# Splitting an attention matrix before its transpose, and transposing it by DMA instead of on TensorE

## The chip, the cores and the metric

The kernel runs on one core of one Trainium2 chip. The metric is the device time of one execution in microseconds; a kernel's time is the median of its runs. Times inside the program are counted from the first instruction of the profiled execution.

## What is computed

The reference takes 128 graphs of 64 nodes with 384 features and runs two residual blocks on them. Cut to what matters:

```python
h = maximum(layernorm(x), 0); x = x + attention(h, adj)       # 12 heads, scores masked by adj, softmax
h = maximum(layernorm(x), 0); x = x + two_layers(h, adj)
# one of the two layers, for each graph:
u = h @ h.T / sqrt(D);  delta = softmax(u) * adj
attn = delta / (sum(delta, -1) + 1e-10)                       # 64 x 64 for each graph
ctx = (attn * upper) @ (h @ wl.T + bl) + diag(attn) * (h @ ws.T + bs) + (attn * lower) @ (h @ wr.T + br)
h = relu(layernorm(ctx) * g + beta)
```

The change is about `attn` of the two layers: how its part above and its part below the diagonal reach TensorE, for the product that gives `ctx`.

## The kernel before

A unit is four graphs, 256 rows, held as two tiles of 128 partitions; there are 32 units. Products that need more than 16-bit precision are made of 16-bit halves: each factor is split into a high half and a low half (the rest), and three products are added. The kernel is a pipeline written out by hand: each engine has its own `body(i)`, and in round i unit i is in the first block's attention ("A"), unit i-1 in the first layer ("E") and unit i-2 in the second layer ("F"). Rounds -2 to 3 and the last ones are unrolled, rounds 4 to 29 are a loop, and `ends()` is a separate order for the last two rounds of TensorE, VectorE, ScalarE and GpSimd. Engines follow their own list strictly in order; semaphores join them, and `wait_bank` makes TensorE wait until the last reader of a PSUM bank is done (tables `FILLS`, `BANKS`, `LAG`, `ENDS`).

The attention matrix of the two layers goes through these steps in a round. The first layer of unit i-1 and the second layer of unit i-2 share them, as four tiles of 128 rows ("joint" tiles; the first and the last time there are two):

- TensorE's `similarity` gives u, ScalarE's `similarity_exp` its exponential, GpSimd's `weigh_adjacency` (L948, L954) the product with the adjacency and then three masked copies in `ea`: above, below and on the diagonal.
- VectorE's `attention_sums` (L1138 to L1144) gives the reciprocal of the row sums, `rden`; `attention_diagonal` (L1150, L1152) the diagonal.
- ScalarE's `attention_scale` (L754) writes `attn` = `ea` * `rden` in 32 bits, 128 columns for each tile: above beside below.
- TensorE's `flip_attention` (L517) transposes the four tiles into PSUM bank 7, in 32 bits against an identity.
- ScalarE's `attention_hi` (L766) copies the bank into the 16-bit high half of `aT`; VectorE's `attention_lo` (L1158) subtracts that from the bank and writes the low half.
- TensorE's `context` (L532) multiplies `aT` with the weighted features `d_half`; `add_same` (L1194) on VectorE adds the diagonal's part.

The other work that the prediction speaks of: `weigh_sides` and `weigh_self` on TensorE (L498, L470) make the weighted features, VectorE's `weigh_full` (L1185) adds the bias out of PSUM (`d_full`, and `c_E` or `c_F` for the diagonal's part), ScalarE (L728) and GpSimd's `weigh_lo` (L963) split them. `mask` (L1230, L1233) on VectorE prepares the next unit's additive mask in `madd`. `attend` (L573) on TensorE, L1306 and L1308 on VectorE (tile `o`, which lies in `hT_full`) and L1057 on GpSimd end the first block's attention and give `x_res`; from it come the statistics of the second norm (L1120), and much later GpSimd's L1001 begins the next unit's residual. `output` (L1241, L1245) on VectorE makes the finished unit's `y`. SyncE issues nearly all DMAs; four times a round it issues a transposing DMA (`hT_A`, `hT_E`, and two for `pT`), each of which turns twelve 128 x 128 blocks of 16 bits.

VectorE's order in the loop, where the change moves it:

```python
weigh_full("DF", "F", 1, uF, 1, (1, 2))
attention_diagonal(v)
mask(i + 1)
weigh_full("DE", "E", 0, uE, 1, (0,))
attention_lo(v)
```

Of the kernel before, what the change touches and what calls it, by code (L numbers as in the profile page):

```python
# [24 lines left out]
ALU = mybir.AluOpType  # L25
# [6 lines left out]
N = 64  # L32
# [25 lines left out]
def wround(r, which):  # L58
# [14 lines left out]
BANKS = {  # L73
    "QK": (0, 1, 2), "V": (3, 6), "TF": (7, 0), "DE": (1, 4, 0, 0, 5, 2), "S": (5, 2, 3, 6), "U": (7,),
    "DF": (1, 4, 5, 2, 3, 6), "A": (7,), "O": (1, 4), "CF": (3, 6), "CE": (4, 7),
}
PER = {}
for _fill in FILLS:
# [3 lines left out]
       "DE": 1, "CE": 1, "TF": 2, "DF": 2, "CF": 2,  # L82
       "U": 1, "A": 1}

# [10 lines left out]
    "u_exp": 1, "d_hiE": 4, "d_hiF": 4,  # L95
    "attn": 1, "a_hi": 1, "exp0": 2, "p_hi": 2,

# [14 lines left out]
def build(nc, x, adj, weights, cols, rows, biases, beta, out):  # L112
    U = x.shape[0] // UG
    ctx = ExitStack()
    with ctx:  # L115
# [121 lines left out]
        def is_last(u):  # L237
# [4 lines left out]
        ENDS = (  # L242
            [("TF", 0, M), ("TF", 1, M), ("U", 0, L)] + [("DE", k, L) for k in range(5)] + [("A", 0, L), ("DE", 5, L)]
            + [("CE", 0, L), ("CE", 1, L)] + [("DF", k, M) for k in range(3)] + [("TF", 0, L), ("TF", 1, L)]
            + [("DF", k, M) for k in range(3, 6)] + [("U", 0, U), ("DF", 0, L), ("DF", 1, L), ("CF", 0, M), ("CF", 1, M)]
            + [("DF", 2, L), ("A", 0, U)] + [("DF", k, L) for k in range(3, 6)] + [("CF", 0, L), ("CF", 1, L)]
        )
# [18 lines left out]
        def wait_bank(pe, i, g, k):  # L266

            mine = BANK_OF[g, k]
            if isinstance(i, int) and (g, k, i - LAG[g]) in ENDS:
                before = [(pg, pk, L - LAG[pg]) for pg, pk in FILLS] + ENDS[:ENDS.index((g, k, i - LAG[g]))]  # L270
                pg, pk, u = [f for f in before if BANK_OF[f[0], f[1]] == mine][-1]
                name, k_read = last_read(pg, pk)
                pe.wait_ge(sem[name], due(name, u, k_read))
                return
            at = FILLS.index((g, k))
            earlier_fills = [(f, 0) for f in reversed(FILLS[:at])]
            for back in (1, 2, 3):
                earlier_fills += [(f, back) for f in reversed(FILLS)]
            for (pg, pk), back in earlier_fills:
                u = i - back - LAG[pg]  # L280
                if BANK_OF[pg, pk] == mine and (joint_live(u) if pg in "UA" else live(u)):
                    name, k_read = last_read(pg, pk)
                    pe.wait_ge(sem[name], due(name, u, k_read))
                    return

        def last_read(g, k):
# [3 lines left out]
                "O": ("o_ready", k + 1), "TF": ("tF_hi", 2 + k),  # L290
                "U": ("u_exp", 1), "A": ("a_lo", 1),
                "D" + g[1:]: (("hs" + g[1:], k // 3 + 1) if k % 3 == 2
# [25 lines left out]
        def _(sp):  # L318
# [29 lines left out]
            def turn_first_layer(uE):  # L348
                if live(uE - 1):
# [21 lines left out]
            def body(i):  # L371
# [42 lines left out]
                if live(i):  # L414
# [3 lines left out]
                    for t in range(T):  # L418
# [26 lines left out]
        def _(pe):  # L445
# [66 lines left out]

            def flip_attention(i, v):
                wait_bank(pe, i, "A", 0)
                pe.wait_ge(sem["attn"], due("attn", v))
                for tile in joint_tiles(v):
                    last = nc.tensor.transpose(ps("A", 0)[:, tile * P:(tile + 1) * P],  # L517
                                               attn[:, tile, :, :].rearrange("p x j -> p (x j)"), ident[:, :])
                last.then_inc(filled["A"], 1)

            def context(i, g, stage_, u, v, slot):
                pe.wait_ge(sem["a_lo"], due("a_lo", v))
                for t in range(T):
# [5 lines left out]
                    for n, (ah, dh) in enumerate(((1, 0), (0, 1), (0, 0))):  # L529
                        for gr in range(G):  # L530
                            own = slice(gr * N, (gr + 1) * N)
                            last = nc.tensor.matmul(ps(g, t)[own, 0:D], aT[:, ah, slot + t, own], d_half[stage_][:, t, gr, dh, :],  # L532
                                                    start=(n == 0), stop=(n == 2))
# [44 lines left out]
            def body(i):  # L578
# [66 lines left out]
            def ends():  # L645
# [10 lines left out]
                weigh_sides(L + 1, "DE", "E", 0, 1, range(G))  # L656
                flip_attention(L + 1, L)
                weigh_self(L + 1, "DE", "E", 0, 1)
# [11 lines left out]
                weigh_self(L + 2, "DF", "F", 1, 0)  # L670
                flip_attention(U + 1, U)
                weigh_sides(L + 2, "DF", "F", 1, 1, range(G))
# [7 lines left out]
        def _(act):  # L680
# [65 lines left out]

            def attention_scale(v):
# [10 lines left out]
            def attention_hi(v):  # L758

                act.wait_ge(filled["A"], nth("A", v, 0))  # L760
                if live(v - 1):
                    if live(v - 2):
                        act.wait_ge(filled["CF"], nth("CF", v - 2, 1))
                    act.wait_ge(filled["CE"], nth("CE", v - 1, 1))
                span = joint_span(v)
                nc.scalar.copy(aT[:, 0, span, :], ps("A", 0)[:, span.start * P:span.stop * P]  # L766
                               .rearrange("p (t i) -> p t i", i=P)).then_inc(sem["a_hi"], 1)

# [41 lines left out]
            def body(i):  # L810
# [39 lines left out]
                if joint_live(v):  # L850
                    attention_scale(v)
                if live(uF):
                    weigh_hi("F", uF, 1)
                if joint_live(v):
                    attention_hi(v)
                if live(uE):
# [11 lines left out]
            def ends():  # L868
# [7 lines left out]
                weigh_hi("E", L, 1, (0,))  # L876
                attention_scale(L)
                weigh_hi("E", L, 1, (1,))
                attention_hi(L)
                weigh_hi("F", M, 0)  # L880
# [4 lines left out]
                weigh_hi("F", L, 0)  # L885
                attention_scale(U)
                attention_hi(U)
# [7 lines left out]
        def _(pool):  # L895
# [46 lines left out]
            def weigh_adjacency(v):  # L942
# [7 lines left out]
                if joint_live(v - 1):  # L950
                    pool.wait_ge(sem["attn"], due("attn", v - 1))
                    pool.wait_ge(sem["diag_sum"], due("diag_sum", v - 1))
# [150 lines left out]
        def _(dve):  # L1103
# [51 lines left out]
            def attention_lo(v):  # L1155
                dve.wait_ge(sem["a_hi"], due("a_hi", v))
                span = joint_span(v)
# [90 lines left out]
            def body(i):  # L1248
# [49 lines left out]
                if joint_live(v):  # L1298
                    attention_lo(v)
                if live(u0):  # L1300
# [27 lines left out]
            def ends():  # L1328
# [4 lines left out]
                attention_sums(L)  # L1333
                weigh_full("DE", "E", 0, L, 1, (0,))
                attention_diagonal(L)
                weigh_full("DE", "E", 0, L, 1, (1,))
                attention_lo(L)
                weigh_full("DE", "E", 0, L, 1, (2,))
# [8 lines left out]
                attention_sums(U)  # L1347
                weigh_full("DF", "F", 1, L, 0, (2,))
                attention_diagonal(U)
                attention_lo(U)  # L1350
                weigh_full("DF", "F", 1, L, 1, range(2))
# [33 lines left out]
```

## Time and profile before

| what | value |
|---|---|
| median of 3 runs (lowest to highest) | 1237.02 us (1235.78 to 1241.05) |
| the profiled execution's own time | 1236.09 us |
| its span, first to last instruction | 1234.5 us |
| mean granted TensorE clock | 0.981 |
| TensorE busy | 1157.0 us, 94% of the span |
| GpSimd busy | 1027.7 us, 83% |
| VectorE busy | 925.3 us, 75% |
| ScalarE busy | 732.9 us, 59% |
| DMA engines, queue of SyncE | 52.4% of 16 engines' span |

In the profile the engines are PE (TensorE's matmuls) and PEld (its weight loads), DVE (VectorE), ACT (ScalarE), POOL (GpSimd) and SP (SyncE). A line such as L517 is a line of the kernel. Busy shares are means over the whole span; what an engine is worth in a round is read from the timeline of that round.

### The profile page before, as it was taken

What the parts mean: (1) busy time and instruction counts of PE and PEld (TensorE: products, weight loads), DVE (VectorE), ACT (ScalarE), POOL (GpSimd) and SP (SyncE); (2) the same over time, 40 slices, a digit from 0 to 9 for tenths busy, and PEclk for the clock granted to TensorE, in tenths of its full rate; (3) what the DMA queues carried; (4) which work ended last, traced back from release to release, by engine and by line L of the source; (5) the groups of instructions that cost most, each with busy time, mean ns of one, the idle gap of its engine ahead of it and who ended that gap; (6) DMA issues with size and microseconds to landing.
All of it is one profiled execution on the core that took longest, in us unless ns stands there. A gap on an engine that the chain in (4) does not pass through costs nothing. (4 is left out here: it accounts for less than half of the span.)

```text
span 1234.5 us, 45451 instructions
## 1 busy us (share of the span) xinstructions
PE 1157.0 (94%) x16832; PEld 813.9 (66%) x16832; DVE 925.3 (75%) x2052; ACT 732.9 (59%) x1662; POOL 1027.7 (83%) x1271
## 2 busy tenths in 40 slices
PE   3479999999999999999999999999999999999783
PEld 2356767767677776766777666677776767766551
DVE  4787778777777887777778777777877777776644
ACT  4645666565666656566666656666666666664451
POOL 3778988889998888989888889988888998886853
PEclk9799999999999999999999999999999999999997
DMA  7856775555666565556666555766555566653411
GB/s 207 199 132 123 139 147 125 125 110 126 129 137 145 128 133 111 119 123 137 145 136 133 112 117 118 147 134 145 129 117 113 123 138 136 146 113 79 97 20 25
DMA packets 385404, 154.93 MB, mean 126 GB/s; under 512 B 340304, under 2 KB 377040, under 8 KB 385360
## 3 DMA queue, kind: packets, MB, share of 16 engines
q1 hardware_dynamic: 376656, 141.74, 52.4%
q0 software_dynamic: 8704, 12.58, 6.2%
q8 instruction: 29, 0.48, 0.2%
q14 instruction: 15, 0.12, 0.0%
HBM read 40.25 MB, written 25.17 MB: 53 GB/s over the span
## 5 line engine op out<-in xcount | busy, mean ns | idle before, releaser
L1185 DVE TENSOR_TENSOR d_full<-bank,bias_rows 128x384 f32<-128x384 f32 x256 | 142.3, 556 | 121.2 <-PE bank L498 120.8
L498 PE MATMUL bank<-w_hi,hT_E 128*64 128x384 f16 x1584 | 213.6, 331 | 5.4 <-issue 2.5
L498 PE MATMUL bank<-w_hi,hT_F 128*64 128x384 f16 x1488 | 194.7, 330 | 0.0
L460 PE MATMUL bank<-hT_A,w_hi 128*128 128x256 f16 x1152 | 192.3, 274 | 0.0
L460 PE MATMUL bank<-hT_A,w_lo 128*128 128x256 f16 x576 | 158.4, 275 | 17.8 <-DMA hT_A<-h_nat 17.8
L963 POOL TENSOR_TENSOR d_half_E<-d_full,d_half_E 128x384 f16<-128x384 f32 x128 | 124.0, 1043 | 10.4 <-ACT d_half_E L728 7.0
L498 PE MATMUL bank<-w_lo,hT_E 128*64 128x384 f16 x792 | 132.3, 329 | 0.0
L498 PEld LDWEIGHTS bank<-w_hi,hT_E 128*64 128x64 f16 x1584 | 92.1, 111 | 54.7 <-issue 21.0
L498 PE MATMUL bank<-w_lo,hT_F 128*64 128x384 f16 x744 | 123.9, 328 | 0.0
L963 POOL TENSOR_TENSOR d_half_F<-d_full,d_half_F 128x384 f16<-128x384 f32 x128 | 115.2, 919 | 10.4 <-ACT d_half_F L728 10.4
L460 PEld LDWEIGHTS bank<-hT_A,w_hi 128*128 128x128 f16 x1152 | 113.5, 99 | 13.4
L498 PEld LDWEIGHTS bank<-w_hi,hT_F 128*64 128x64 f16 x1488 | 85.0, 110 | 53.1 <-issue 19.2
L773 ACT ACTIVATE p_nat<-s 128x768 f16<-128x768 f32 x64 | 53.5, 836 | 109.3 <-POOL s L1008 109.3
L1016 POOL TENSOR_TENSOR p_nat<-s,p_nat 128x768 f16<-128x768 f32 x64 | 105.3, 1666 | 13.8 <-ACT s L775 13.7
L470 PE MATMUL bank<-w_hi,hT_E 128*128 128x384 f16 x396 | 108.2, 328 | 2.5 <-issue 2.5
L1008 POOL TENSOR_TENSOR s<-s,s_max 128x768 f32<-128x768 f32 x64 | 101.2, 1628 | 5.0 <-DVE s_max L1210 4.9
L470 PE MATMUL bank<-w_hi,hT_F 128*128 128x384 f16 x372 | 101.5, 328 | 0.0
L728 ACT CAST d_half_E<-d_full 128x384 f16<-128x384 f32 x128 | 64.1, 537 | 59.6 <-DVE d_full L1185 59.5
L470 PE MATMUL bank<-w_hi,hT_A 128*128 128x384 f16 x384 | 98.8, 326 | 0.0
L754 ACT ACTIVATE attn<-ea,rden 128x128 f32<-128x128 f32 x128 | 41.0, 390 | 88.0 <-POOL ea L954 72.1
L980 POOL TENSOR_TENSOR z_nat<-z,z_nat 128x384 f16<-128x384 f32 x64 | 58.5, 915 | 29.9 <-ACT z L718 29.9
L1001 POOL TENSOR_TENSOR x_res<-x_res,param_rows 128x768 f32<-128x768 f32 x32 | 58.4, 1826 | 29.7 <-DVE y L1245 29.5
(135 smaller groups left out, 3215.0 us busy)
## 6 DMA issues: line engine op xcount, KB each, us to landing
v_dup<-v_both SPq DMA_DIRECT2D x128, 198.0 KB, 5.6
x_ln<-x SPq DMA_DIRECT2D x32, 384.0 KB, 3.9
x_res<-x SPq DMA_DIRECT2D x32, 384.0 KB, 3.6
qx_both<-q_both SPq DMA_DIRECT2D x128, 96.0 KB, 2.3
out<-x_res SPq DMA_DIRECT2D x32, 384.0 KB, 2.5
out<-y POOLq DMA_DIRECT2D x32, 384.0 KB, 6.9
adj<-adj SPq DMA_DIRECT2D x64, 64.0 KB, 2.4
adjs<-adj SPq DMA_DIRECT2D x31, 128.0 KB, 4.2
```

The lines of the kernel that those rows point to most:

```text
L460: last = nc.tensor.matmul(out_ap, wh[:, w, c, m * P:(m + 1) * P], h_[:, c, hh, node0:node0 + nodes], start=(n == 0), stop=(n == 3 * C - 1))
L470: last = nc.tensor.matmul(out_ap, h_[:, c, hh, t * P:(t + 1) * P], wh[:, w, c, :], start=(n == 0), stop=(n == 3 * C - 1))
L498: last = nc.tensor.matmul(out[side * N:(side + 1) * N, 0:D], h_[:, c, hh, at], wh[:, wround(r, which), c, :], start=(n == 0), stop=(n == 3 ...
L728: nc.scalar.copy(d_half[stage_][:, t, gr, 0, :], d_full[:, of, gr, :])\
L754: last = nc.scalar.activation(attn[:, tile, :, :], ea[:, tile, 0:2, :], ACT.Identity, scale=rden[:, tile:tile + 1])
L773: nc.scalar.activation(p_nat[:, t, :, 0:4:3, :], s[:, t, :, :].rearrange("p a (g k) -> p a g k", g=G), ACT.Exp).then_inc(sem["p_hi"], 1)
L963: nc.gpsimd.tensor_tensor(d_half[stage_][:, t, gr, 1, :], d_full[:, of, gr, :], d_half[stage_][:, t, gr, 0, :], ALU.subtract)\
L980: nc.gpsimd.tensor_tensor(z_nat[:, :, 1, t, :], z1[:, t, :].rearrange("p (c d) -> p c d", c=C), z_nat[:, :, 0, t, :], ALU.subtract).then_i ...
L1001: nc.gpsimd.tensor_tensor(x_res[:, :, :], x_res[:, :, :], param_rows[:, 0:1, :].to_broadcast([P, T, D]), ALU.add)\
L1008: nc.gpsimd.tensor_tensor(rows_of, rows_of, s_max[:, t, :].unsqueeze(2).to_broadcast([P, PAIRS * G, N]), ALU.subtract).then_inc(sem["s_sub ...
L1016: nc.gpsimd.tensor_tensor(p_nat[:, t, :, 1:3, :], s[:, t, :, :].rearrange("p a (g k) -> p a g k", g=G), p_nat[:, t, :, 0:4:3, :], ALU.subt ...
L1185: nc.vector.tensor_tensor(dst, ps(g, 3 * t + which)[:, 0:D], bias_rows[:, r, which // 2, :], ALU.add)\
```

## The change

`attn` becomes a 16-bit tile with two halves beside each other. ScalarE writes the high half straight from `ea` and `rden` (the new `attention_hi`, in the place of `attention_scale`); VectorE's new `attention_lo` makes the low half, `ea` * `rden` minus the high half, one instruction for each tile. SyncE's new `turn_attention` transposes both halves of all tiles with one DMA into `aT`, behind the two transposes of `pT`. TensorE's `flip_attention` is gone, and so are its fill "A" of bank 7, the copy L766 and the subtraction L1158; `context` waits for the DMA. On VectorE the sum of the first layer's first side moves ahead of the diagonal and the mask. `ends()` is changed in the same way.

```diff
-    + [("DE", 3), ("A", 0), ("O", 0), ("O", 1), ("DE", 4), ("DE", 5), ("CF", 0), ("CF", 1), ("CE", 0), ("CE", 1)]
+    + [("DE", 3), ("O", 0), ("O", 1), ("DE", 4), ("DE", 5), ("CF", 0), ("CF", 1), ("CE", 0), ("CE", 1)]
...
-        attn = sb("attn", [P, 2 * T, 2, N])
-        aT = sb("aT", [P, 2, 2 * T, P], F16)
+        attn = sb("attn", [P, 2 * T, 2, 2, N], F16)
+        aT = sb("aT", [P, 2 * T, 2, P], F16)
...
+            def turn_attention(v):
+                sp.wait_ge(sem["a_hi"], due("a_hi", v))
+                sp.wait_ge(sem["a_lo"], due("a_lo", v))
+                if live(v - 1):
+                    if live(v - 2):
+                        sp.wait_ge(filled["CF"], nth("CF", v - 2, 1))
+                    sp.wait_ge(filled["CE"], nth("CE", v - 1, 1))
+                sp.nop(nofuse=True)
+                span = joint_span(v)
+                sp.dma_start_transpose(aT[:, span, :, :].rearrange("p t x i -> p (t x) i"),
+                                       attn[:, span, :, :, :].rearrange("p t x s j -> p (t x s j)"))\
+                  .then_inc(sem["a_turned"], 16)
...
+                if joint_live(v):
+                    turn_attention(v)
...
             def context(i, g, stage_, u, v, slot):
-                pe.wait_ge(sem["a_lo"], due("a_lo", v))
+                pe.wait_ge(sem["a_turned"], due("a_turned", v))
...
-                if joint_live(v):
-                    flip_attention(i, v)
...
+            def attention_hi(v):
                 act.wait_ge(sem["ea"], due("ea", v))
                 act.wait_ge(sem["rden"], due("rden", v))
                 if joint_live(v - 1):
-                    act.wait_ge(filled["A"], nth("A", v - 1, 0))
+                    act.wait_ge(sem["a_turned"], due("a_turned", v - 1))
                 for tile in joint_tiles(v):
-                    last = nc.scalar.activation(attn[:, tile, :, :], ea[:, tile, 0:2, :], ACT.Identity,
+                    last = nc.scalar.activation(attn[:, tile, 0, :, :], ea[:, tile, 0:2, :], ACT.Identity,
                                                 scale=rden[:, tile:tile + 1])
-                last.then_inc(sem["attn"], 1)
+                last.then_inc(sem["a_hi"], 1)
...
             def attention_lo(v):
                 dve.wait_ge(sem["a_hi"], due("a_hi", v))
-                span = joint_span(v)
-                nc.vector.tensor_tensor(aT[:, 1, span, :], ps("A", 0)[:, span.start * P:span.stop * P]
-                                        .rearrange("p (t i) -> p t i", i=P), aT[:, 0, span, :], ALU.subtract)\
-                    .then_inc(sem["a_lo"], 1)
+                for tile in joint_tiles(v):
+                    last = nc.vector.scalar_tensor_tensor(attn[:, tile, 1, :, :], ea[:, tile, 0:2, :], rden[:, tile:tile + 1],
+                                                          attn[:, tile, 0, :, :], ALU.mult, ALU.subtract)
+                last.then_inc(sem["a_lo"], 1)
...
-                    weigh_full("DF", "F", 1, uF, 1, (1, 2))
+                    weigh_full("DF", "F", 1, uF, 1, (1,))
+                if joint_live(v):
+                    attention_lo(v)
+                if live(uF):
+                    weigh_full("DF", "F", 1, uF, 1, (2,))
+                if live(uE):
+                    weigh_full("DE", "E", 0, uE, 1, (0,))
                 if joint_live(v):
                     attention_diagonal(v)
                 if live(i + 1):
                     mask(i + 1)
-                if live(uE):
-                    weigh_full("DE", "E", 0, uE, 1, (0,))
-                if joint_live(v):
-                    attention_lo(v)
```

VectorE in an unrolled round (the loop has the same order), from the reciprocal of the row sums to the first block's attention output, before (line numbers of the kernel before):

```order
L1144 RECIPROCAL rden<-den 128x4
L1185 TENSOR_TENSOR d_full<-bank,bias_rows 128x384
L1185 TENSOR_TENSOR c_F<-bank,bias_rows 128x384
L1150 TENSOR_REDUCE diag_sum<-ea 128x4
L1152 TENSOR_TENSOR diag<-diag_sum,rden 128x4
L1230 TENSOR_SCALAR madd<-adj 128x256
L1233 SCALAR_TENSOR_TENSOR madd<-adj,beta_col,madd 128x256
L1185 TENSOR_TENSOR d_full<-bank,bias_rows 128x384
L1158 TENSOR_TENSOR aT<-bank,aT 128x512
L1306 RECIPROCAL o_rsum<-bank 128x12
L1308 TENSOR_TENSOR hT_full<-bank,o_rsum 128x384
```

The same piece in the changed kernel (its own line numbers):

```order
L1134 RECIPROCAL rden<-den 128x4
L1175 TENSOR_TENSOR d_full<-bank,bias_rows 128x384
L1148 SCALAR_TENSOR_TENSOR attn<-ea,rden,attn 128x128 x4
L1175 TENSOR_TENSOR c_F<-bank,bias_rows 128x384
L1175 TENSOR_TENSOR d_full<-bank,bias_rows 128x384
L1140 TENSOR_REDUCE diag_sum<-ea 128x4
L1142 TENSOR_TENSOR diag<-diag_sum,rden 128x4
L1220 TENSOR_SCALAR madd<-adj 128x256
L1223 SCALAR_TENSOR_TENSOR madd<-adj,beta_col,madd 128x256
L1298 RECIPROCAL o_rsum<-bank 128x12
L1300 TENSOR_TENSOR hT_full<-bank,o_rsum 128x384
```

The low half is now four instructions ahead of `c_F` in place of one ahead of the output, and the diagonal and the mask have moved behind the first layer's sum `d_full`, directly ahead of the output.

SyncE's DMAs of an unrolled round in the changed kernel, from the additive inputs to the store; `pT` holds the turned probabilities and `aT` the turned attention:

```order
L425 DMA adjs<-adj 128x4x64
L436 DMA_TRANSPOSE pT<-p_nat 128x12x128 x2
L368 DMA_TRANSPOSE aT<-attn 128x8x128
L326 DMA adj<-adj 64x4x64 x2
L454 DMA out<-x_res 128x2x384
```

The third of these is new, eight blocks of 128 x 128; nothing else moved in SyncE's list.

## Rows read from the trace of the kernel before

**Rows 1.** Busy time by stretch: PE, PEld, DVE, ACT, POOL; then clock, DMA share, GB/s.
```profile
593.50:629.30 35.80, 35.80 (x528) 25.18 (x527) 27.97 (x64) 22.40 (x51) 31.68 (x40) 1.00 0.60 125
```
**Rows 2.** Timeline of PE, one round: start us, duration us, instruction [idle before, its end].
```profile
600.68 0.20 PE L551 MATMUL bank<-k_hi,qx_both 128*128 128x64 f16 x1
...
616.53 0.66 PE L517 MATMUL bank<-ident,attn 128*128 128x128 f32 x4
617.11 1.70 PE L573 MATMUL bank<-v_dup,pT 128*64 128x33 f16 x96
...
621.79 1.17 PE L532 MATMUL bank<-d_half_F,aT 128*64 128x384 f16 x12
...
636.49 0.20 PE L551 MATMUL bank<-k_hi,qx_both 128*128 128x64 f16 x1
```
**Rows 3.** Timeline of DVE, the same round.
```profile
615.05 0.56 DVE L1185 TENSOR_TENSOR c_F<-bank,bias_rows 128x384 f32<-128x384 f32 x1 [0.90 <-PE bank L470]
...
615.97 0.16 DVE L1152 TENSOR_TENSOR diag<-diag_sum,rden 128x4 f32<-128x4 f32 x1
...
616.41 0.48 DVE L1233 SCALAR_TENSOR_TENSOR madd<-adj,beta_col,madd 128x256 f32<-128x256 f32 x1
616.81 0.55 DVE L1185 TENSOR_TENSOR d_full<-bank,bias_rows 128x384 f32<-128x384 f32 x1
617.84 0.69 DVE L1158 TENSOR_TENSOR aT<-bank,aT 128x512 f16<-128x512 f32 x1 [0.48 <-ACT aT L766]
...
618.70 0.56 DVE L1308 TENSOR_TENSOR hT_full<-bank,o_rsum 128x384 f32<-128x384 f32 x1
...
623.59 1.14 DVE L1194 SCALAR_TENSOR_TENSOR c_E<-c_E,diag,bank 128x384 f32<-128x384 f32 x2 [0.73 <-PE bank L532]
...
631.26 1.80 DVE L1245 SCALAR_TENSOR_TENSOR y<-y,rstd_F,param_rows 128x384 f32<-128x384 f32 x2
```
**Rows 4.** Timeline of POOL, the same round.
```profile
615.67 0.73 POOL L934 TENSOR_TENSOR rstd<-ve,half_power 128x2 f32<-128x2 f32 x1
616.49 0.46 POOL L939 TENSOR_TENSOR shift<-neg_mean,rstd 128x2 f32<-128x2 f32 x1
616.91 1.78 POOL L963 TENSOR_TENSOR d_half_F<-d_full,d_half_F 128x384 f16<-128x384 f32 x2
618.66 0.91 POOL L963 TENSOR_TENSOR d_half_E<-d_full,d_half_E 128x384 f16<-128x384 f32 x1
619.53 1.95 POOL L1057 TENSOR_TENSOR x_res<-hT_full,x_res 128x384 f32<-128x384 f32 x2
...
623.88 0.20 POOL L939 TENSOR_TENSOR shift<-neg_mean,rstd 128x2 f32<-128x2 f32 x1
...
633.23 1.82 POOL L1001 TENSOR_TENSOR x_res<-x_res,param_rows 128x768 f32<-128x768 f32 x1 [1.11 <-DVE y L1245]
```
**Rows 5.** Timeline of ACT, the same round.
```profile
613.66 1.28 ACT L754 ACTIVATE attn<-ea,rden 128x128 f32<-128x128 f32 x4 [2.68 <-POOL ea L954]
```
**Rows 6.** Line L422, the transposing DMA of pT: from issue to landing.
```profile
DMA to landing us min/median/max: 3.7/3.9/5.6
```
**Rows 7.** Timelines of DVE and POOL, an early round where the mask met GpSimd's splits.
```profile
114.50 1.17 DVE L1233 SCALAR_TENSOR_TENSOR madd<-adj,beta_col,madd 128x256 f32<-128x256 f32 x1
...
114.48 1.97 POOL L963 TENSOR_TENSOR d_half_F<-d_full,d_half_F 128x384 f16<-128x384 f32 x2
```
**Rows 8.** Timelines of ACT and PE in the last rounds, and one stretch as in Rows 1.
```profile
1186.04 1.27 ACT L754 ACTIVATE attn<-ea,rden 128x128 f32<-128x128 f32 x4
...
1172.00 1.54 PE L452 MATMUL bank<-ident,c_E 128*128 128x128 f32 x6 [6.37 <-ACT c_E L693]
...
1189.58 1.17 PE L532 MATMUL bank<-d_half_E,aT 128*64 128x384 f16 x12
...
1209.79 0.41 PE L517 MATMUL bank<-ident,attn 128*128 128x128 f32 x2 [2.07 <-ACT attn L754]
...
1172.00:1178.40 6.40, 4.70 (x56) 3.57 (x58) 1.83 (x4) 3.58 (x7) 3.07 (x4) 0.50 0.19 38
```

More of the change, by code:

```diff
@@ L74 @@
     "QK": (0, 1, 2), "V": (3, 6), "TF": (7, 0), "DE": (1, 4, 0, 0, 5, 2), "S": (5, 2, 3, 6), "U": (7,),
-    "DF": (1, 4, 5, 2, 3, 6), "A": (7,), "O": (1, 4), "CF": (3, 6), "CE": (4, 7),
+    "DF": (1, 4, 5, 2, 3, 6), "O": (1, 4), "CF": (3, 6), "CE": (4, 7),
 }
@@ L82 @@
        "DE": 1, "CE": 1, "TF": 2, "DF": 2, "CF": 2,
-       "U": 1, "A": 1}
+       "U": 1}
 BANK_OF = {(g, k): b for g, of in BANKS.items() for k, b in enumerate(of)}
@@ L95 @@
     "u_exp": 1, "d_hiE": 4, "d_hiF": 4,
-    "attn": 1, "a_hi": 1, "exp0": 2, "p_hi": 2,
+    "a_hi": 1, "a_turned": 16, "exp0": 2, "p_hi": 2,
     "q_lo": 6, "v_lo": 2, "a_lo": 1, "d_fullE": 4, "d_fullF": 4, "hsE": 2, "hsF": 2,
@@ L242, in build @@
         ENDS = (
-            [("TF", 0, M), ("TF", 1, M), ("U", 0, L)] + [("DE", k, L) for k in range(5)] + [("A", 0, L), ("DE", 5, L)]
+            [("TF", 0, M), ("TF", 1, M), ("U", 0, L)] + [("DE", k, L) for k in range(6)]
             + [("CE", 0, L), ("CE", 1, L)] + [("DF", k, M) for k in range(3)] + [("TF", 0, L), ("TF", 1, L)]
             + [("DF", k, M) for k in range(3, 6)] + [("U", 0, U), ("DF", 0, L), ("DF", 1, L), ("CF", 0, M), ("CF", 1, M)]
-            + [("DF", 2, L), ("A", 0, U)] + [("DF", k, L) for k in range(3, 6)] + [("CF", 0, L), ("CF", 1, L)]
+            + [("DF", 2, L)] + [("DF", k, L) for k in range(3, 6)] + [("CF", 0, L), ("CF", 1, L)]
         )
@@ L280, in wait_bank @@
                 u = i - back - LAG[pg]
-                if BANK_OF[pg, pk] == mine and (joint_live(u) if pg in "UA" else live(u)):
+                if BANK_OF[pg, pk] == mine and (joint_live(u) if pg == "U" else live(u)):
                     name, k_read = last_read(pg, pk)
@@ L290, in last_read @@
                 "O": ("o_ready", k + 1), "TF": ("tF_hi", 2 + k),
-                "U": ("u_exp", 1), "A": ("a_lo", 1),
+                "U": ("u_exp", 1),
                 "D" + g[1:]: (("hs" + g[1:], k // 3 + 1) if k % 3 == 2
@@ L511, in weigh_self @@
                 dense(ps(g, 3 * t + 2)[:, 0:D], wround(r, 1), h_of(stage_, i - LAG[g]), t).then_inc(filled[g], 1)
[L513 to L519, printed above, removed]
             def context(i, g, stage_, u, v, slot):
-                pe.wait_ge(sem["a_lo"], due("a_lo", v))
+                pe.wait_ge(sem["a_turned"], due("a_turned", v))
                 for t in range(T):
@@ L531, in context @@
                             own = slice(gr * N, (gr + 1) * N)
-                            last = nc.tensor.matmul(ps(g, t)[own, 0:D], aT[:, ah, slot + t, own], d_half[stage_][:, t, gr, dh, :],
+                            last = nc.tensor.matmul(ps(g, t)[own, 0:D], aT[:, slot + t, ah, own], d_half[stage_][:, t, gr, dh, :],
                                                     start=(n == 0), stop=(n == 2))
@@ L751, in attention_scale @@
                 if joint_live(v - 1):
-                    act.wait_ge(filled["A"], nth("A", v - 1, 0))
+                    act.wait_ge(sem["a_turned"], due("a_turned", v - 1))
                 for tile in joint_tiles(v):
-                    last = nc.scalar.activation(attn[:, tile, :, :], ea[:, tile, 0:2, :], ACT.Identity,
+                    last = nc.scalar.activation(attn[:, tile, 0, :, :], ea[:, tile, 0:2, :], ACT.Identity,
                                                 scale=rden[:, tile:tile + 1])
-                last.then_inc(sem["attn"], 1)
[L758 to L764, printed above, removed]
-                span = joint_span(v)
-                nc.scalar.copy(aT[:, 0, span, :], ps("A", 0)[:, span.start * P:span.stop * P]
-                               .rearrange("p (t i) -> p t i", i=P)).then_inc(sem["a_hi"], 1)
+                last.then_inc(sem["a_hi"], 1)
             def exp_scores(u, t):
@@ L850, in body @@
                 if joint_live(v):
-                    attention_scale(v)
+                    attention_hi(v)
                 if live(uF):
                     weigh_hi("F", uF, 1)
-                if joint_live(v):
-                    attention_hi(v)
                 if live(uE):
@@ L876, in ends @@
                 weigh_hi("E", L, 1, (0,))
-                attention_scale(L)
+                attention_hi(L)
                 weigh_hi("E", L, 1, (1,))
-                attention_hi(L)
                 weigh_hi("F", M, 0)
@@ L885, in ends @@
                 weigh_hi("F", L, 0)
-                attention_scale(U)
                 attention_hi(U)
@@ L950, in weigh_adjacency @@
                 if joint_live(v - 1):
-                    pool.wait_ge(sem["attn"], due("attn", v - 1))
+                    pool.wait_ge(sem["a_hi"], due("a_hi", v - 1))
+                    pool.wait_ge(sem["a_lo"], due("a_lo", v - 1))
                     pool.wait_ge(sem["diag_sum"], due("diag_sum", v - 1))
@@ L1334, in ends @@
                 weigh_full("DE", "E", 0, L, 1, (0,))
+                attention_lo(L)
                 attention_diagonal(L)
                 weigh_full("DE", "E", 0, L, 1, (1,))
-                attention_lo(L)
                 weigh_full("DE", "E", 0, L, 1, (2,))
@@ L1348, in ends @@
                 weigh_full("DF", "F", 1, L, 0, (2,))
+                attention_lo(U)
                 attention_diagonal(U)
-                attention_lo(U)
                 weigh_full("DF", "F", 1, L, 1, range(2))
```

5 lines of the change are left out of this document (removed).

## The prediction

> **What bounds the kernel now.** I read the table of stretches by round first, then one steady round on each engine, then the chain of waits, and the last rounds at the end. L551, a product of the first block's scores, starts at 600.68 and again at 636.49, so a round is 35.81 us [rows 2], and in it TensorE is busy 35.80 of 35.80 us at the full granted clock (1.00) [rows 1]. VectorE is busy 27.97 and GpSimd 31.68 of them. The reader should see that TensorE is the bound of the steady state, so that work taken from it counts, but that it is not far ahead of a loop through the other engines. That loop shows in three short waits: GpSimd's L1001 begins at 633.23, 1.11 us idle, right after VectorE's `y` (ends 631.26 + 1.80 = 633.06) [rows 3, 4]; from there GpSimd carries the next unit's residual to `x_res` (L1057, begins at 619.53 in the round shown) without a wait that another engine could shorten; `x_res` gives the statistics, which VectorE must have done before `c_E` (L1194, 623.59), where it waits only 0.73 us for TensorE's context [rows 3]; and `c_E` leads on to the next `y`. So this loop alone would need 35.81 - 0.73 = 35.08 us.
>
> The profiled execution took 1236.09 us (span 1234.5); the median of the runs is 0.93 above it. The sum is made against 1236.09, and 0.93 is added at the end. Of the steps on the joint tiles 31 have four tiles (32 units pass the two layers one round apart, the first and the last step have two); I count 30 steady rounds between them.
>
> **1. The flip leaves TensorE.** The four transposes take from 616.53 to the start of the next instruction at 617.11, 0.58 us [rows 2]. TensorE is gapless, so its round could fall to 35.23. At 30 rounds this would be -17.4 us: the largest gain that this change can give in the steady state.
>
> **2. What is late next.** The loop. If `x_res` comes d later than now, the loop needs 35.08 + d, and the round is the larger of 35.23 and that. Up to d = 0.15 nothing is lost; at d = 0.73 the gain is gone. Everything hangs on d.
>
> **3. VectorE's new low half.** The high half ends at 613.66 + 1.28 = 614.94 [rows 5], when VectorE is idle (0.90 us ahead of `c_F` at 615.05) [rows 3]. The four instructions of 128 columns aren't in this trace. Below: L1158 did the same 512 elements in 0.69. Above: four times the 0.48 of L1233, the same form over 256 columns, 1.94. I take 0.69 and three starts of 0.16 (L1152, the shortest instruction there), 1.17, as each has a quarter of the columns [rows 3]. They end near 616.2, and `c_F` (0.56) near 616.8. The first layer's sum then begins where it does now (616.81) and ends at 617.36. Behind it come the diagonal and the mask, between the end of `c_F` and that sum now (615.61 to 616.81, 1.2 us): until 618.56. L1158, which stood there until 618.53, is gone. So the output L1308 begins where it did (618.70), and ends at 619.26, 0.27 ahead of `x_res`: nothing is lost, if nobody is in the way.
>
> **4. Who is in the way.** The mask now runs while GpSimd does its three splits (616.91 to 619.57) [rows 4]; before, it ran beside L939. In an early round, where L1233 began with a split, it took 1.17 instead of 0.48, and the pair of splits 1.97 instead of 1.78 [rows 7]. If that happens once each round, the output ends 0.69 later, 619.95, and `x_res` begins 0.42 later. GpSimd itself gains about as much as it loses: L939 took 0.46 beside the mask and 0.20 elsewhere in the same round, so 0.26 back against 0.19 [rows 4, 7]. So d is 0 if they pass each other, 0.42 if the second instruction of the mask is caught once, and more if several are. I take d = 0.4, since the row that shows a meeting is nearer to the new order than the rows that show none: the round is 35.48, the gain 0.33, over 30 rounds **-9.9 us**.
>
> A rule speaks against this place. In this trace the short L1152 (615.97, 0.16) ran undelayed inside GpSimd's L934 (615.67 to 616.40) [rows 3, 4], so not each pair of instructions blocks. The Trainium skill (SBUF — State Buffer, Who interferes with whom) says that VectorE's second read port is GpSimd's too, and that whichever comes first holds it for its whole instruction; by it the split's first instruction, and `c_F` with it, would also wait behind L934; as an estimate d would be 0.4 + 0.73 = 1.13, the round 36.21 and the whole 1252.
>
> **5. The transposing DMA.** `pT`'s DMAs turn twelve blocks and land after 3.7 at least, 3.9 in the median, 5.6 at most [rows 6]. With 616.2 for the low half, 0.17 for a hand-over (as from `y` to L1001) and 3.9, the eight blocks lie in `aT` at 620.3. TensorE needs them at 621.79 - 0.58 = 621.21 [rows 2]: hidden, by 0.9. Fewer blocks could only be quicker; a slow one lands at 622.0, and is the second rival. SyncE's next DMAs, the adjacency and the store, wait for the mask and for `x_res` in any case, so its new wait delays nothing. ScalarE loses a copy, GpSimd's list is unchanged; neither ends a wait of TensorE here.
>
> **6. The ends.** In the last rounds the order isn't gapless. At the first, the high half ends at 1186.04 + 1.27 = 1187.31 [rows 8]; with 1.17 + 0.17 + 3.9 the context could begin at 1192.5 instead of 1189.58: **+2.9**. TensorE idles about as long. After a wait of 2.07 the clock held, but behind one of 6.37 it was at 0.50 for 6.40 us, 3.2 us of work lost [rows 8]; for a wait between these I take the middle of 0 and 3.2, **+1.6**. At the second, the wait of 2.07 ahead of the flip and the flip (at least 0.33 of its 0.41) are gone from TensorE, though the DMA may bring back some: -2.4 to 0, I take **-2.1**, as other products stand between it and the context. In the opening rounds the low half meets GpSimd once: 0 to 1.2, I take **+0.7** (one 0.69 of rows 7).
>
> The sum: -9.9 + 2.9 + 1.6 - 2.1 + 0.7 = -6.8, so 1229.3, and with 0.93 **1230**. The ends and the opening together are +3.1, and stand in each case below.
>
> **The rivals.**
>
> *Full gain.* VectorE and GpSimd pass each other, d is at most 0.15, and TensorE's 0.58 is kept: -17.4 + 3.1 gives 1222.7. For it: the 0.27 of room ahead of `x_res`, and L1152's undelayed run. Against: rows 7, where the same two instructions met.
>
> *Slower: three instructions caught instead of one.* The diagonal and both instructions of the mask stand in front of three splits in a row without a pause. If two of them are each caught as in rows 7, d = 2 x 0.69 + 0.1 - 0.27 = 1.2, and the round is 36.28: 30 x 0.47 = +14.1, with the ends +17.2, **1254** (1248 to 1260 for d of 1.0 to 1.4). It decides from d = 0.63 on, where the ends eat what is left: that is when VectorE comes to the diagonal behind the start of the first split and every later split starts ahead of it again. Against it: GpSimd's splits end at 619.57, so whatever waits is free by then.
>
> *The DMA is late.* If eight blocks land after 5.6, at 622.0, 0.78 behind TensorE's need, the round is 35.23 + 0.78 = 36.01, +6.0 over 30 rounds, +3.1 and another 1.7 at the first end: **1248**. For it: the DMA comes behind the two of `pT` in its queue and beside `adjs`; against: the median is 3.9 for half as much again. The trace has twelve blocks landing in 3.9, 0.33 for each. The Trainium skill (VectorE: DVE Perf Modes, The three transpose paths) gives 1309 ns for one block by DMA against 390 on TensorE; eight in turn would be 10.5 us by that figure, and an estimate of the whole near 1400. The rows disagree with it.
>
> *No change.* What TensorE loses in one place it waits for in another, as its bank for the first layer's sum is needed as before: 1234 to 1240.
>
> **How the numbers follow.** Partial gain (d of 0.2 to 0.6, 1225 to 1236) 0.45; full gain 0.20; slower by the mask 0.20; late DMA 0.08; no change 0.07. The likeliest gives 1230. A difference of 0.5%, 6.2 us, is what a measurement here can tell from none: 1230.8 and 1243.2. Faster by more: the full gain and a good half of the partial, 0.46. Slower by more: the mask and the DMA, 0.27. The rest, 0.27, is the same. The range goes from 1220, just under the full gain, to 1252, which leaves out the worse half of the slower case.
>
> **What would show it.** Between the starts of L551: 35.2, 35.5 or 36.1 and more tell the cases apart. The mask's second instruction: near 1.1 us for the forecast, 0.48 for the full gain; both mask instructions long for the slower case. The four instructions of the low half together: 1.2. The wait ahead of TensorE's context: none, or one on the DMA. The forecast is wrong if TensorE waits for something other than this loop, above all for the DMA, or if `x_res` begins no later than now and the round still stays above 35.3.

## The result: slower, and where the time went

The changed kernel takes 1252.57 us (median of 4 runs, 1251.97 to 1253.02) against 1236.97 for the kernel before on the same chip: ratio 1.0122, 95% interval 1.0105 to 1.014. The prediction was 1230 with a range of 1220 to 1252. It is wrong in direction and just outside its range; of the rivals, the slower one with several instructions held up, 1254, came closest and named the mechanism.

The span grew from 1234.5 to 1251.4 us. The starts of the first product of a round divide this. Timeline of PE, kernel before (start, duration, instruction), two rounds 27 apart:

```profile
134.88 0.20 PE L551 MATMUL bank<-k_hi,qx_both 128*128 128x64 f16 x1
...
1101.97 0.20 PE L551 MATMUL bank<-k_hi,qx_both 128*128 128x64 f16 x1
```

The same two rounds in the changed kernel, and one round between them:

```profile
136.60 0.20 PE L559 MATMUL bank<-k_hi,qx_both 128*128 128x64 f16 x1
...
573.02 0.20 PE L559 MATMUL bank<-k_hi,qx_both 128*128 128x64 f16 x1
...
594.42 0.65 PE L540 MATMUL bank<-d_half_E,aT 128*64 128x384 f16 x6
...
596.02 0.68 PE L540 MATMUL bank<-d_half_E,aT 128*64 128x384 f16 x6 [0.95 <-POOL d_half_E L953]
...
609.28 0.20 PE L559 MATMUL bank<-k_hi,qx_both 128*128 128x64 f16 x1
...
1117.95 0.20 PE L559 MATMUL bank<-k_hi,qx_both 128*128 128x64 f16 x1
```

27 rounds took 967.1 us before and 981.4 now: 35.82 and 36.35 for each, +14.3 in all. The opening costs +1.7 (134.88 to 136.60), the ends the remaining +0.9. So the loss lies in the steady rounds, where the prediction had a gain.

In the round shown (36.26 us) TensorE has a wait that it didn't have before: between the two halves of the first layer's context it idles 0.95 us for GpSimd's split of the weighted features. In this round the context doesn't wait for the DMA. Groups of PE and DVE, whole span (busy us, mean ns | idle before, and for whom):

```profile
L540 PE MATMUL bank<-d_half_E,aT 128*64 128x384 f16 x384 | 42.9, 329 | 28.9 <-POOL d_half_E L953 24.2 <-DMA aT<-attn 3.9 <-issue 0.8
...
L1223 DVE SCALAR_TENSOR_TENSOR madd<-adj,beta_col,madd 128x256 f32<-128x256 f32 x32 | 31.1, 971 | 1.1
L1142 DVE TENSOR_TENSOR diag<-diag_sum,rden 128x4 f32<-128x4 f32 x31 | 18.8, 606 | 1.1
```

24.2 us of waiting are for GpSimd; the 3.9 for the DMA are a single wait in the last rounds. What makes GpSimd late is read from the two timelines. DVE, the round of 573.02:

```profile
587.42 1.14 DVE L1148 SCALAR_TENSOR_TENSOR attn<-ea,rden,attn 128x128 f16<-128x128 f32 x4 [0.83 <-ACT attn L758]
588.48 0.55 DVE L1175 TENSOR_TENSOR c_F<-bank,bias_rows 128x384 f32<-128x384 f32 x1
589.07 0.56 DVE L1175 TENSOR_TENSOR d_full<-bank,bias_rows 128x384 f32<-128x384 f32 x1
589.54 0.41 DVE L1140 TENSOR_REDUCE diag_sum<-ea 128x4 f32<-128x256 f32 x1
589.99 0.93 DVE L1142 TENSOR_TENSOR diag<-diag_sum,rden 128x4 f32<-128x4 f32 x1
590.84 0.28 DVE L1220 TENSOR_SCALAR madd<-adj 128x256 f32<-128x256 f32 x1
591.16 1.02 DVE L1223 SCALAR_TENSOR_TENSOR madd<-adj,beta_col,madd 128x256 f32<-128x256 f32 x1
...
592.35 0.56 DVE L1300 TENSOR_TENSOR hT_full<-bank,o_rsum 128x384 f32<-128x384 f32 x1
```

POOL, the same round:

```profile
588.13 0.76 POOL L923 TENSOR_TENSOR rstd<-ve,half_power 128x2 f32<-128x2 f32 x1
...
589.11 1.79 POOL L953 TENSOR_TENSOR d_half_F<-d_full,d_half_F 128x384 f16<-128x384 f32 x2
590.86 1.03 POOL L953 TENSOR_TENSOR d_half_E<-d_full,d_half_E 128x384 f16<-128x384 f32 x1
593.05 1.96 POOL L1047 TENSOR_TENSOR x_res<-hT_full,x_res 128x384 f32<-128x384 f32 x2 [1.16 <-DVE hT_full L1300]
594.97 0.91 POOL L953 TENSOR_TENSOR d_half_E<-d_full,d_half_E 128x384 f16<-128x384 f32 x1
```

Counted from the start of its round, the first layer's sum comes where it came (16.13 before, 16.05 now). Behind it the diagonal's product, four numbers for each partition, takes 0.93 instead of 0.16 and ends with GpSimd's pair of splits; the mask's second instruction takes 1.02 instead of 0.48 and ends 0.28 behind the third split [rows 3]. Together that is 1.31 us, and the output begins 1.31 later in its round (18.02, now 19.33). GpSimd, which before went from its splits to `x_res` without a pause [rows 4], now idles 1.16 for the output, and `x_res` begins at 20.03 instead of 18.85: d = 1.18. Behind `x_res` stands the split that TensorE's context waits for.

The other rounds vary. Over the 27, the mask's second instruction takes 1.01 or 1.02 in each, the diagonal's product 0.19 to 0.95, and d is 1.07 in the mean (0.80 to 1.53).

### The profile page after: what moved, and what is told of

It is laid out like the page before. It is cut to its first block and busy times, and to the rows that moved or that the text cites. A ratio compares the mean times of both kernels' runs of the same rounds, so it can differ in the third digit from the quotient of the medians.

```text
span 1251.4 us, 45374 instructions
## 1 busy us (share of the span) xinstructions
PE 1145.3 (92%) x16704; PEld 815.2 (65%) x16704; DVE 974.0 (78%) x2147; ACT 715.0 (57%) x1629; POOL 1027.9 (82%) x1271
## 5 line engine op out<-in xcount | busy, mean ns | idle before, releaser
L476 PE MATMUL bank<-hT_A,w_lo 128*128 128x256 f16 x576 | 158.9, 276 | 18.2 <-DMA hT_A<-h_nat 18.2
L514 PE MATMUL bank<-w_lo,hT_E 128*64 128x384 f16 x792 | 135.9, 329 | 0.0
L953 POOL TENSOR_TENSOR d_half_E<-d_full,d_half_E 128x384 f16<-128x384 f32 x128 | 127.6, 1072 | 9.6 <-ACT d_half_E L732 9.6
L514 PEld LDWEIGHTS bank<-w_hi,hT_E 128*64 128x64 f16 x1584 | 99.0, 111 | 52.3 <-issue 25.0
L766 ACT ACTIVATE p_nat<-s 128x768 f16<-128x768 f32 x64 | 53.7, 839 | 108.6 <-POOL s L998 108.1
L758 ACT ACTIVATE attn<-ea,rden 128x128 f16<-128x128 f32 x128 | 41.0, 390 | 95.3 <-POOL ea L944 51.5
L1047 POOL TENSOR_TENSOR x_res<-hT_full,x_res 128x384 f32<-128x384 f32 x64 | 62.7, 1000 | 33.4 <-DVE hT_full L1300 33.3
```

The lines of the kernel that those rows point to most:

```text
L476: last = nc.tensor.matmul(out_ap, wh[:, w, c, m * P:(m + 1) * P], h_[:, c, hh, node0:node0 + nodes], start=(n == 0), stop=(n == 3 * C - 1))
L514: last = nc.tensor.matmul(out[side * N:(side + 1) * N, 0:D], h_[:, c, hh, at], wh[:, wround(r, which), c, :], start=(n == 0), stop=(n == 3 ...
L758: last = nc.scalar.activation(attn[:, tile, 0, :, :], ea[:, tile, 0:2, :], ACT.Identity, scale=rden[:, tile:tile + 1])
L766: nc.scalar.activation(p_nat[:, t, :, 0:4:3, :], s[:, t, :, :].rearrange("p a (g k) -> p a g k", g=G), ACT.Exp).then_inc(sem["p_hi"], 1)
L953: nc.gpsimd.tensor_tensor(d_half[stage_][:, t, gr, 1, :], d_full[:, of, gr, :], d_half[stage_][:, t, gr, 0, :], ALU.subtract)\
L1047: nc.gpsimd.tensor_tensor(x_res[:, t, :], o[:, t, :], x_res[:, t, :], ALU.add)\
```

## The experiments

Theory M (meetings): instructions of VectorE that read two tiles in SBUF are held up by GpSimd's splits, in the place to which the change moved them; the output, `x_res` and the split behind it come late. Theory D: the transposing DMA costs the time, by its landing or by its traffic. Rival O: moving the first layer's sum ahead was in itself the mistake. All edits are to the changed kernel unless the text says otherwise, and are shown without the `if` lines around the calls; times are compared with the kernel before, run on the same chip (1237.3 to 1237.9 us).

**Both taken out of the way.** The diagonal and the mask are each cut into their two instructions, and placed apart:

```diff
     weigh_full("DF", "F", 1, uF, 1, (1,))
+    diagonal_sum(v)
+    mask_zero(i + 1)
     attention_lo(v)
+    diagonal_product(v)
+    mask_sum(i + 1)
     weigh_full("DF", "F", 1, uF, 1, (2,))
     weigh_full("DE", "E", 0, uE, 1, (0,))
-    attention_diagonal(v)
-    mask(i + 1)
```

> The diagonal's sum and the mask's first instruction fill VectorE's idle stretch ahead of the low half, the diagonal's product and the mask's second instruction stand between the low half and c_F, where GpSimd has only two-element instructions. Theory M (instructions of VectorE that read two tiles in SBUF are caught by GpSimd's splits, the output and with it x_res come 1.2 us late): none of them is caught, the pair takes about 0.16 and 0.48 us, the round falls to 35.2 to 35.4, the time to 1219 to 1228. Theory D (the transposing DMA, by its landing or its traffic, is what costs): the order of VectorE changes nothing, 1248 to 1256.

Measured: 1226.04 us, ratio 0.9912 (0.9884 to 0.994). Most rounds are 35.10 to 35.64 us; five of the 27 take 36.0 to 36.3, and in these the diagonal's product is held up after all (0.90), which I hadn't expected. D is out as the cause of the loss: the DMA is unchanged (it lands after 3.1 us in the median in both kernels), and the time is 26.5 us shorter. The mask's first instruction, which reads one tile, was held up instead in its new place; of DVE's groups:

```profile
L1224 DVE TENSOR_SCALAR madd<-adj 128x256 f32<-128x256 f32 x32 | 21.4, 669 | 0.0
L1229 DVE SCALAR_TENSOR_TENSOR madd<-adj,beta_col,madd 128x256 f32<-128x256 f32 x32 | 15.1, 473 | 0.1
```

**Only the mask taken away**, and **only the diagonal taken away**:

```diff
+    mask_zero(i + 1)
     attention_lo(v)
+    mask_sum(i + 1)
     weigh_full("DF", "F", 1, uF, 1, (2,))
     weigh_full("DE", "E", 0, uE, 1, (0,))
     attention_diagonal(v)
-    mask(i + 1)
```

```diff
+    diagonal_sum(v)
     attention_lo(v)
+    diagonal_product(v)
     weigh_full("DF", "F", 1, uF, 1, (2,))
     weigh_full("DE", "E", 0, uE, 1, (0,))
-    attention_diagonal(v)
     mask(i + 1)
```

> Only the mask is taken from behind the first layer's sum (its first instruction ahead of the low half, its second between the low half and c_F); the diagonal stays where the change put it. Theory M: the diagonal's product is still caught (0.9 us), the mask is not (0.48); the output comes about 1.15 us earlier than in the change, x_res is late by at most 0.1, round 35.2 to 35.4, 1219 to 1228. Theory D: 1248 to 1256.

> Only the diagonal is taken from behind the first layer's sum; the mask stays there. Theory M: the mask's second instruction is still caught (0.9 to 1.1 us), the output comes 0.7 to 0.85 us earlier than in the change, x_res is late by 0.3 to 0.5, round 35.4 to 35.6, 1226 to 1234. If each caught instruction cost the whole, this would stay above 1240. Theory D: 1248 to 1256.

Measured: 1228.80 (ratio 0.9924, 0.9907 to 0.9941) and 1226.34 (0.991, 0.9892 to 0.9927). The first missed its bound by 0.8 us: the mask's second instruction was still held up in 8 of 25 steady rounds. Either alone gives back 24 to 26 us, nearly as much as both together did above (26.5): each takes its own instructions off the stretch ahead of the output as well, and what is left of the other's delay nearly fits into the room there.

**The old order on VectorE, with the DMA.**

```diff
     attention_lo(v)
     weigh_full("DF", "F", 1, uF, 1, (2,))
-    weigh_full("DE", "E", 0, uE, 1, (0,))
     attention_diagonal(v)
     mask(i + 1)
+    weigh_full("DE", "E", 0, uE, 1, (0,))
```

> The transposing DMA stays, but VectorE takes diagonal and mask ahead of the first layer's sum again, as before the change (behind the low half and c_F). Theory M: they stand at the start of GpSimd's splits now, since the low half pushed them back by 1.1 us, and are caught all the same; besides, the first layer's sum and so GpSimd's third split come 1.5 to 2 us late: round 36.4 to 37.0, 1255 to 1273. Rival O (moving the sum ahead was itself the mistake): this would be faster than the change, 1236 to 1246. Theory D: 1248 to 1256.

Measured: 1261.38 (ratio 1.0194, 1.0176 to 1.0213). O is out for the change as it stands: with the low half ahead, the sum had to move ahead too, or it would have cost 9 us more. TensorE's wait for GpSimd grew from 24.2 to 31.0 us:

```profile
L540 PE MATMUL bank<-d_half_E,aT 128*64 128x384 f16 x384 | 42.8, 329 | 37.5 <-POOL d_half_E L953 31.0 <-DMA aT<-attn 3.9 <-issue 2.6
```

**The sum moved ahead, without the DMA.** An edit to the kernel before:

```diff
     weigh_full("DF", "F", 1, uF, 1, (1, 2))
+    weigh_full("DE", "E", 0, uE, 1, (0,))
     attention_diagonal(v)
     mask(i + 1)
-    weigh_full("DE", "E", 0, uE, 1, (0,))
     attention_lo(v)
```

> The kernel before, with the flip on TensorE, and of the change only this: VectorE takes the first layer's sum ahead of the diagonal and the mask. Theory M: the sum waits for its bank while diagonal and mask, which filled that wait, move in among GpSimd's splits; x_res comes 1.5 to 2.3 us late, round 36.6 to 37.4, 1258 to 1282. Theory D: no DMA is added, so it is as fast as before, 1233 to 1241.

Measured: 1266.48 (ratio 1.024, 1.0224 to 1.0255). The loss comes without any DMA. The same two instructions are long, and TensorE's context waits for the same split:

```profile
L1233 DVE SCALAR_TENSOR_TENSOR madd<-adj,beta_col,madd 128x256 f32<-128x256 f32 x32 | 32.3, 1010 | 1.1
L1152 DVE TENSOR_TENSOR diag<-diag_sum,rden 128x4 f32<-128x4 f32 (+1 forms) x33 | 23.0, 697 | 1.1
...
L532 PE MATMUL bank<-d_half_E,aT 128*64 128x384 f16 x384 | 42.1, 327 | 20.5 <-POOL d_half_E L963 18.0 <-issue 2.4
```

So diagonal and mask stood in a good place before: in the time that VectorE waits for the sum's bank (1.12 us in this run's round of 614.21), while GpSimd has only instructions on two elements.

**The low half in the old place.** VectorE in the order of before throughout:

```diff
     weigh_full("DF", "F", 1, uF, 1, (1,))
-    attention_lo(v)
     weigh_full("DF", "F", 1, uF, 1, (2,))
-    weigh_full("DE", "E", 0, uE, 1, (0,))
     attention_diagonal(v)
     mask(i + 1)
+    weigh_full("DE", "E", 0, uE, 1, (0,))
+    attention_lo(v)
```

> The transposing DMA stays; VectorE has the order of before throughout, with the low half in the place of the old subtraction, behind the first layer's sum. Diagonal and mask meet nothing (0.16 and 0.48 us). Theory M with the DMA's price: the low half is done 2.3 us later than in the change, the DMA lands 3.5 us behind it, TensorE's context waits 0.8 to 1.2 us for the DMA in each round, round 35.9 to 36.4, 1240 to 1255, and the wait is on the DMA, no longer on GpSimd's split. If the DMA had slack enough, 1218 to 1228.

Measured: 1301.33 (ratio 1.0511, 1.0492 to 1.0529), far beyond what I expected, though the wait is the expected one. I hadn't counted that the low half reads two tiles in SBUF itself and now meets the splits. One round, DVE:

```profile
609.54 2.80 DVE L1152 SCALAR_TENSOR_TENSOR attn<-ea,rden,attn 128x128 f16<-128x128 f32 x4
```

and PE:

```profile
615.98 1.17 PE L540 MATMUL bank<-d_half_F,aT 128*64 128x384 f16 x12 [2.57 <-DMA aT<-attn]
```

2.80 instead of 1.14 us, and the DMA is late by 2.57 where I expected about 1. The low half ends 3.9 us later in its round than in the changed kernel, and the DMA hasn't that much room. What the later place costs without the meeting no run shows.

**The two held-up instructions left out.** The diagonal isn't scaled by the reciprocal of the row sums, and the mask lacks beta times the adjacency (the semaphores' part of the edit isn't shown):

```diff
-    nc.vector.tensor_reduce(diag_sum[:, span], ea[:, span, 2, :], AX_X, ALU.add)
-    nc.vector.tensor_tensor(diag[:, span], diag_sum[:, span], rden[:, span], ALU.mult)
+    nc.vector.tensor_reduce(diag[:, span], ea[:, span, 2, :], AX_X, ALU.add)
...
-    nc.vector.scalar_tensor_tensor(madd[:, :, :], adj0[:, :, :], beta_col[:, 0:1], madd[:, :, :],
-                                   ALU.mult, ALU.add)
```

> The change with two instructions of VectorE left out: the diagonal's product with the reciprocal of the row sums, and the mask's second instruction (beta times the adjacency); all else stands where the change put it. Theory M: the two that were caught are gone, x_res is late by nothing, round 35.1 to 35.3, 1217 to 1225. If the loss came from anything else in the change (the DMA, the low half, the sum moved ahead), 1240 or more.

Measured: 1219.06 (ratio 0.9849, 0.9833 to 0.9866). All that the change loses against this, 33.5 us, lies in these two. That it is their place and not their own length, 0.64 us a round when nothing holds them up, is shown by the second of the next two versions, which has both and is as fast.

**Two versions meant to win.**

The first:

```diff
+    diagonal_sum(v)
     attention_lo(v)
+    mask_zero(i + 1)
+    mask_sum(i + 1)
     weigh_full("DF", "F", 1, uF, 1, (2,))
     weigh_full("DE", "E", 0, uE, 1, (0,))
-    attention_diagonal(v)
-    mask(i + 1)
...
+    diagonal_product(v)
     add_same("CE", "E", uE, v, T)
```

The second, against the first:

```diff
     weigh_full("DF", "F", 1, uF, 0, (2,))
+    mask_zero(i + 1)
     weigh_full("DF", "F", 1, uF, 1, (0,))
...
     attention_lo(v)
-    mask_zero(i + 1)
     mask_sum(i + 1)
```

> A version meant to beat both: the diagonal's sum (one source, never caught so far) in VectorE's idle stretch ahead of the low half, both instructions of the mask between the low half and c_F, the diagonal's product just ahead of c_E. Theory M: nothing is caught, all rounds 35.1 to 35.3, 1218 to 1225, at or below the versions run so far (1226). If instead the rounds are as uneven as there, the meetings are not what is left.

> A second version meant to beat both: the diagonal's sum in VectorE's idle stretch ahead of the low half, the mask's first instruction in the idle stretch behind the second layer's c_F sum of the first side, only the mask's second instruction between the low half and c_F, the diagonal's product just ahead of c_E. Theory M: the second instruction begins 0.3 us earlier than in the version before and ahead of GpSimd's splits in nearly all rounds; rounds 35.1 to 35.4, 1218 to 1226. If the mask's second instruction is still caught in a third of the rounds, 1226 to 1231.

Measured: 1229.76 (ratio 0.9939, 0.9921 to 0.9956) and **1219.03** (0.985, 0.9831 to 0.9869). The first missed: the mask's second instruction was held up in 9 of 25 steady rounds. The second beats both kernels, by 18.2 us the one before and by 33.5 the changed one, and is as fast as the kernel with the work left out. One of its rounds, DVE:

```profile
604.20 0.67 DVE L1224 TENSOR_SCALAR madd<-adj 128x256 f32<-128x256 f32 x1
...
608.24 1.14 DVE L1152 SCALAR_TENSOR_TENSOR attn<-ea,rden,attn 128x128 f16<-128x128 f32 x4 [0.49 <-ACT attn L758]
609.29 0.48 DVE L1229 SCALAR_TENSOR_TENSOR madd<-adj,beta_col,madd 128x256 f32<-128x256 f32 x1
...
615.80 0.15 DVE L1146 TENSOR_TENSOR diag<-diag_sum,rden 128x4 f32<-128x4 f32 x1
```

POOL and PE, the same round:

```profile
609.93 1.78 POOL L953 TENSOR_TENSOR d_half_F<-d_full,d_half_F 128x384 f16<-128x384 f32 x2
611.68 0.91 POOL L953 TENSOR_TENSOR d_half_E<-d_full,d_half_E 128x384 f16<-128x384 f32 x1
612.55 1.95 POOL L1047 TENSOR_TENSOR x_res<-hT_full,x_res 128x384 f32<-128x384 f32 x2
```

```profile
593.97 0.20 PE L559 MATMUL bank<-k_hi,qx_both 128*128 128x64 f16 x1
...
629.07 0.20 PE L559 MATMUL bank<-k_hi,qx_both 128*128 128x64 f16 x1
```

In this round the mask's second instruction begins 0.64 us ahead of the splits and the diagonal's product runs well behind them, both in their shortest time; GpSimd goes into `x_res` without a pause, and the round is 35.10. The mask's first instruction is still held up (0.67), but in a stretch in which VectorE waits for TensorE anyway.

**Why only some rounds.** The trace of the first of the two versions shows what decides. `den` (L1131), a part of the row sums ahead of the high half, reads two tiles in SBUF, four numbers for each partition. In the round of 561.09 it begins while GpSimd writes the masked copies `ea`, and ends with them:

```profile
572.04 1.82 POOL L944 TENSOR_TENSOR ea<-m_s,sides 128x768 f32<-128x768 f32 x1
573.51 0.37 DVE L1131 SCALAR_TENSOR_TENSOR den<-esum,easum 128x4 f32<-128x4 f32 x1
```

In the round of 631.80 `ea` ends just before `den` begins, GpSimd is already in its next pair of splits, and `den` ends with the first of the pair:

```profile
642.39 1.82 POOL L944 TENSOR_TENSOR ea<-m_s,sides 128x768 f32<-128x768 f32 x1
644.18 1.78 POOL L953 TENSOR_TENSOR d_half_F<-d_full,d_half_F 128x384 f16<-128x384 f32 x2
644.23 0.88 DVE L1131 SCALAR_TENSOR_TENSOR den<-esum,easum 128x4 f32<-128x4 f32 x1
648.09 1.02 DVE L1229 SCALAR_TENSOR_TENSOR madd<-adj,beta_col,madd 128x256 f32<-128x256 f32 x1
```

In the 9 rounds in which the mask's second instruction is held up, `den` takes 0.87 to 0.93; in the other 16 it takes 0.16 to 0.38. Behind a long `den` the high half begins 13.60 to 13.66 into the round instead of 12.88 to 13.10, the low half comes later with it, and the mask falls among the splits. The 8 rounds of the version with only the mask taken away, and the five slow ones with both taken out of the way, are those with a long `den` too. In the second of the last two versions `den` is long in one of 27 rounds, and in that one the mask's second instruction takes 1.14. So this version is fast because that meeting is rare in it, and its earlier mask doesn't get past the splits when it happens.

## Why the prediction was wrong, step by step

1. *The flip leaves TensorE*, 0.58 a round: the mechanism is right, the term was too small. The rounds in which TensorE waits for nothing, seen in the versions above, are 35.10 instead of 35.81, 0.71 less; 0.58 was only the time to the start of the next instruction.
2. *What is late next*: that `x_res` decides is right. The place at which TensorE pays is another than I named: not `c_E`, but the context's second half, by way of the split behind `x_res`. In the round shown, d of 1.18 gives 36.26 by my rule 35.08 + d and 36.26 in the trace, but so close an agreement is luck: over the 27 rounds the mean d of 1.07 gives 36.15, and the trace 36.35. Part of the rest is a second wait that I hadn't named: in 15 of these rounds TensorE waits, 3.8 us in all, for VectorE's `k_lo` (L1209), which stands behind `c_E` in VectorE's list.
3. *The low half*: 1.17 forecast, 1.14 measured; `c_F` came 1.09 later in its round (I had 1.15).
4. *Who is in the way*: **this step failed.** I let one instruction, the mask's second, be held up once, and took d = 0.4. Two are, as in the slower rival: 0.77 for the diagonal's product and 0.54 for the mask, less the room of 0.27, plus 0.14 for GpSimd's start, are the 1.18 of the round shown. The slower rival's sign, both instructions of the mask long, didn't show: the first kept its 0.28. My estimate of 1252 for a low half that waits behind L934 (now L923) lies nearest to the measured 1252.57, by luck: the low half didn't wait there. I had thought the diagonal's product safe because it ran undelayed inside L934, and it is the larger of the two. In its new place it stood beside other instructions of GpSimd: the splits. What I should have asked of the trace is with which instructions each would now stand, not whether it had been held up where it was; rows 7 had the answer for the splits.
5. *The DMA*: hidden, as forecast. It lands after 3.1 in the median; of the 27 rounds only the first waits for it, 0.33 us. The transposes of L368 in its trace:

```profile
DMA to landing us min/median/max: 2.4/3.1/4.7
```

The Trainium skill (VectorE: DVE Perf Modes, The three transpose paths) gives 1309 ns for one block by DMA; eight blocks in 3.1 us disagree with taking them one after another at that figure.

6. *The ends*: +3.1 forecast with the opening, 16.9 - 14.3 = +2.6 measured. The sum is near by luck: the opening costs +1.7 where I had +0.7, the ends +0.9 where I had +2.4. In the last rounds the context waits 3.88 for the DMA (I had 2.9), and the granted clock falls behind that: 0.62 and then 0.81 are the means of two stretches, and from 1207.7 to 1210.7 it is 0.50, the lower level of 1.2 GHz. That is 1.7 us of work lost in 6 (I had 1.6). PE, and the stretches behind the wait (PE, PEld, DVE, ACT, POOL busy; clock; DMA share; GB/s):

```profile
1206.73 1.48 PE L540 MATMUL bank<-d_half_E,aT 128*64 128x384 f16 x12 [3.88 <-DMA aT<-attn]
```

```profile
1206.70:1209.70 3.00, 2.97 (x24) 2.28 (x26) 2.06 (x4) 0.00 (x0) 0.00 (x0) 0.62 0.00 0
1209.70:1212.70 3.00, 3.00 (x30) 2.11 (x27) 1.06 (x5) 0.51 (x1) 1.70 (x5) 0.81 0.00 0
```

What stays open: why `ea` ends late enough for a short `den` in some rounds and not in others, and so why the meeting is rare in the last version.

## What to carry to other kernels

An instruction that moves to another place in one engine's list gets new neighbours on the other engines. Before moving a small instruction out of the way of a large one, look at what runs on GpSimd at its new time, and take its price from rows where those two have met. And when a change seems to lose, look at what else it moved: here the kernel with the transposing DMA is 1.5% faster than the one before, once the diagonal and the mask on VectorE are placed in quiet stretches.

## What the runs showed of the hardware

- An instruction of four numbers for each partition took 0.93 us instead of 0.16, because it began at 589.99, the very time at which GpSimd began its second split, and ended with it. Its own size didn't matter; what was left of the split did.
- Which instructions were held up: two tiles in SBUF as sources (the diagonal's product, the mask's second, `den`, and the low half where it stood behind the sum), and also the mask's first with a single source in 32 bits (0.67 instead of 0.28). The reduction L1140 kept its 0.41 beside the splits, and those that read a bank kept their 0.55. The Trainium skill (SBUF — State Buffer, Who interferes with whom) sorts them in this way: two sources in SBUF, and `tensor_scalar` in a two-port mode, share GpSimd's ports and wait for its whole instruction, a reduction never does. The runs agree for the splits.
- GpSimd's instruction on two elements did not hold up the low half: in the round shown it went through L923 (588.13, 0.76) at its usual pace, four in 1.14. By the rule of that page its last instruction would have waited there; the measurement decides.
